# Several distance products in one PSUM bank, closed together by one product of repeated norms

### What is the reference?

```python
def _pairwise_euclidean(a, b):
    aa = jnp.sum(a * a, axis=-1)[:, None]
    bb = jnp.sum(b * b, axis=-1)[None, :]
    return jnp.sqrt(jnp.maximum(aa + bb - 2.0 * (a @ b.T), 0.0))
D = _pairwise_euclidean(small, large)      # 512 x 1024 for each batch
R = _dtw_cost(D)                           # R[i,j] = D[i,j] + min(R[i-1,j], R[i,j-1], R[i-1,j-1])
# the cheapest path is traced back through R, and token i is added to each context position on its way
```

### What was edited?

Products of one piece that fit into one bank together form a group: 512 // width of them, which is 10, 8, 6, 5, 4 and 4 in the six pieces, and a shorter group for what is left of the 33. `groups` lists them (40 groups: 4, 5, 6, 7, 9 and 9), and `place` says in which group and at which column of the bank a product lies. `tiles(g)` now writes all products of a group side by side into bank g % 4, only the first of them with the flag that starts an accumulation, and `close(g)` adds the token norms to all of them with one matrix product, which reads the same four rows once for each product of the group (a step of 0 in its access pattern). There are 40 closings where there were 198.

A bank is written again only when the whole group that it held was read. `prod` counts groups, and VectorE and ScalarE wait for the group of their product; what they read, and how many instructions they run, stays.

At the start TensorE now runs two groups (20 products), the token norms, a third group, then the closings of the three, and then group by group.

```diff
+        groups, place = [], {}
+        for q, (a, z) in enumerate(cuts):
+            per = 512 // (z - a)
+            for k0 in range(0, RB, per):
+                ks = range(k0, min(k0 + per, RB))
+                for k in ks:
+                    place[q * RB + k] = (len(groups), (k - k0) * (z - a))
+                groups.append((q, ks))
+        first_of = [q * RB + ks[0] for q, ks in groups]
...
-                    if n >= 4 + RB:
-                        pe.wait_ge(rectified, n - 3 - RB)
-                    elif n >= 4:
-                        pe.wait_ge(clipped, n - 3)
...
+                    if g >= 4:
+
+                        n = first_of[g - 3]
+                        if n > RB:
+                            pe.wait_ge(rectified, n - RB)
+                        else:
+                            pe.wait_ge(clipped, n)
+                    for k in ks:
+                        c = place[q * RB + k][1]
+                        for h in range(DH):
+                            for b in range(B):
+                                nc.tensor.matmul(ps[g % 4][32 * b:32 * b + 32, c:c + z - a], ctxT[:, b, h, k:PADI:RB],
+                                                 xnT[:, h, b * S + a:b * S + z], start=(h == 0 and k == ks[0]), stop=False,
+                                                 tile_position=(0, 32 * b), skip_group_check=True)
...
+                    row = rows_j[:, a:z]
+                    nc.tensor.matmul(ps[g % 4][:, 0:len(ks) * (z - a)], share[:, :],
+                                     ap_of(row, 0, [row.ap[0], [0, len(ks)], [1, z - a]]), start=False, stop=True,
+                                     skip_group_check=True).then_inc(prod, 1)
...
-                for n in range(4):
-                    tiles(n)
+                tiles(0)
+                tiles(1)
...
+                tiles(2)
                 pe.wait_ge(told, 16)
                 pe.wait_ge(jnormed, 1)
-                for n in range(4):
-                    close(n)
-                for n in range(4, len(cuts) * RB):
-                    tiles(n)
-                    close(n)
+                for g in range(3):
+                    close(g)
+                for g in range(3, len(groups)):
+                    tiles(g)
+                    close(g)
```

More of the change, by code:

```diff
@@ L343, in _, with tiles, close @@
             def _(pe):
-                def tiles(n):
-                    (a, z), k = cuts[n // RB], n % RB
-                    if n >= 4 + RB:
-                        pe.wait_ge(rectified, n - 3 - RB)
-                    elif n >= 4:
-                        pe.wait_ge(clipped, n - 3)
[L351 to L360, removed]
-                for n in range(4):
-                    tiles(n)
+                def tiles(g):
+                    q, ks = groups[g]
+                    a, z = cuts[q]
+                    if g >= 4:
[11 more added lines that the diff above has]
+                                                 tile_position=(0, 32 * b), skip_group_check=True)
+                def close(g):
+                    q, ks = groups[g]
+                    a, z = cuts[q]
+                    row = rows_j[:, a:z]
[4 more added lines that the diff above has]
+                tiles(1)
                 for b in range(B):
@@ L396, in _ @@
                 for k in range(RB):
-                    dve.wait_ge(prod, k + 1)
-                    nc.vector.tensor_scalar(stage[0][:, 0:WIDTHS[0], k], ps[k % 4][:, 0:WIDTHS[0]], norms[:, k:k + 1], 0.0, ALU.add,
+                    g, c = place[k]
+                    dve.wait_ge(prod, g + 1)
+                    nc.vector.tensor_scalar(stage[0][:, 0:WIDTHS[0], k], ps[g % 4][:, c:c + WIDTHS[0]], norms[:, k:k + 1], 0.0, ALU.add,
                                             ALU.max).then_inc(clipped, 1)
@@ L490, in rectify @@
                     a, z = cuts[q]
-                    act.wait_ge(prod, n + 1)
+                    g, c = place[n]
+                    act.wait_ge(prod, g + 1)
                     if k == 0 and q >= 2:
@@ L496, in rectify @@
                                 act.wait_ge(stored[j], 16)
-                    nc.scalar.activation(stage[q % 2][:, 0:z - a, k], ps[n % 4][:, 0:z - a], ACT.Relu,
+                    nc.scalar.activation(stage[q % 2][:, 0:z - a, k], ps[g % 4][:, c:c + z - a], ACT.Relu,
                                          bias=norms[:, k:k + 1]).then_inc(rectified, 1)
```

### Where does the old version spend its time?

The page is one execution under the profiler, slowest core; times in us unless marked ns, Lnnn a source line. Parts: engine busy times, 40 slices in busy tenths (PEclk is TensorE's granted clock), DMA queues, the critical chain, the costliest instruction groups (busy, mean ns, idle before and its releaser), DMA issues. The chain is left out here.

```text
span 2623.7 us, 39283 instructions
## 1 busy us (share of the span) xinstructions
PE 1852.2 (71%) x12876; PEld 1103.4 (42%) x12876; DVE 1653.3 (63%) x6821; ACT 983.9 (37%) x1859; POOL 283.9 (11%) x269
## 2 busy tenths in 40 slices
PE   6999810532648888733979705999999999824884
PEld 3776510102545555431655504444454444222553
DVE  5479999897658888330101145776777776356984
ACT  1355432310016666400202002566666666622331
POOL 2000000000000000022000130000000000024662
PEclk9555555555869999955989957899999999966997
DMA  4111110300010000025031123010100000010000
GB/s 163 44 64 52 58 58 29 100 0 1 21 41 9 9 9 2 1 93 187 24 134 58 38 66 122 1 57 1 57 1 1 25 1 1 1 33 0 0 1 32
DMA packets 60542, 104.94 MB, mean 40 GB/s; under 512 B 7480, under 2 KB 42738, under 8 KB 58702
## 3 DMA queue, kind: packets, MB, share of 16 engines
q1 hardware_dynamic: 42660, 72.92, 8.0%
q10 hardware_dynamic: 14640, 22.28, 2.4%
q0 software_dynamic: 3072, 7.53, 0.9%
HBM read 70.73 MB, written 32.85 MB: 39 GB/s over the span
## 5 line engine op out<-in xcount | busy, mean ns | idle before, releaser
L1078 DVE CUSTOM_DVE_ANT_0 xam_junk<-xam_s,xa_mask_q 128x512 bf16<-128x512 f32 x512 | 339.6, 688 | 170.6 <-PE xam_s L985 169.8
L1151 ACT ACTIVATE xam_exp<-xam_s 128x512 f32<-128x512 f32 x512 | 299.7, 598 | 204.1 <-PE xam_s L1019 197.1
L985 PE MATMUL xam_s<-xa_kT,xa_qT 96*128 96x512 bf16 x512 | 197.8, 389 | 12.6 <-DVE xam_max L1078 11.1
L1016 PE MATMUL xam_s<-xa_qT,xa_kT 99*128 99x512 bf16 x512 | 196.7, 384 | 13.7 <-ACT xam_exp L1151 12.9
L1019 PE MATMUL xam_s<-xa_mask_k,identb 128*128 128x512 bf16 x512 | 195.3, 381 | 0.0
L353 PE MATMUL ps_d<-xnT,ctxT 128*32 128x112 f32 (+4 forms) x3168 | 158.2, 348 | 9.8 <-ACT stage L497 8.6
L430 DVE TENSOR_TENSOR_SCAN cost<-m,cost,dist_chunk 128x33 f32<-128x33 f32 x576 | 164.1, 285 | 0.1
L1078 DVE CUSTOM_DVE_ANT_0 l0m_junk<-l0m_s,l_tri_q 128x128 bf16<-128x128 f32 (+3 forms) x256 | 118.9, 488 | 45.6 <-PE l0m_s L985 42.8
L359 PE MATMUL ps_d<-rows_j,share 4*128 4x112 f32 (+4 forms) x396 | 140.8, 457 | 0.8 <-ACT rows_j L469 0.8
L1600 PE MATMUL ex_up<-ex_xT,ex_w 128*128 128x512 f32 x256 | 122.1, 637 | 22.6 <-DVE ex_xT L1632 13.1
L1030 PE MATMUL xam_o<-xam_exp,xa_vt 128*32 128x512 f32 x1024 | 137.2, 605 | 0.0
(11 more groups left out here) (323 smaller groups left out, 3859.7 us busy)
## 6 DMA issues: line engine op xcount, KB each, us to landing
dist_chunk<-dist SPq DMA_DIRECT2D x36, 264.0 KB
ex_w<-L_ffn_W ACTq DMA_DIRECT2D x8, 1024.0 KB, 15.9
ex_w<-L_ffn_W SPq DMA_DIRECT2D x8, 1024.0 KB, 15.9
xa_mask<-mask_BxSxS_ik SPq DMA_DIRECT2D x4, 2048.0 KB, 11.2
ctx_nat<-ctx ACTq DMA_DIRECT2D x4, 1024.0 KB, 14.3
x_sb<-x SPq DMA_DIRECT2D x2, 2048.0 KB, 12.1
ctxT_d<-ctxT SPq DMA_DIRECT2D x4, 1024.0 KB, 9.0
ctx_rows<-ctx SPq DMA_DIRECT2D x1, 4096.0 KB, 15.3
```

What stands on the lines that cost most here:

```text
L985: nc.tensor.matmul(ps1[n % 2][:, 0:w], qT[0:STK, slot(g, h), qt * P:(qt + 1) * P], kT[0:STK, slot(g, h), f * 512:f * 512 + w], start=True, ...
L1016: nc.tensor.matmul(o[:, q0:512], kT[:, slot(g, h), kt * P:(kt + 1) * P], qT[:, slot(g, h), q0:512], start=True, stop=False)
L1078: nc.vector.tensor_tensor_reduce(junk[:, n % NJ, 0:w], ps1[n % 2][:, 0:w], heads.bias_q(g, qt, f), 1.0, NEG * 4, ALU.add, ALU.max, mx[:, g ...
L1151: nc.scalar.activation(ebuf[at % NE][:, q0:512], ps2[at % 2][:, q0:512], ACT.Exp).then_inc(exped, 1)
```

### How long did it take before?

| | |
|---|---|
| median of three runs | 2625.43 us |
| the profiled execution | 2625.44 us, span 2623.7 us |
| TensorE busy | 1852.2 us, 71% |
| VectorE busy | 1653.3 us, 63% |
| ScalarE busy | 983.9 us, 37% |
| alignment: first distance product to the end of the recurrence | 52 to 474 us of the span |

### What did the forecast say?

TensorE's beat of 1.07 us a product, more than half of it closing, was taken to bound the kernel. Gains of 18.0 + 23.0 = 41.0 us from 2625.44 gave 2584.4, stated as 2584.5 us, range 2578 to 2600.

### Faster or slower?

The kernel now needs 1.5% less time.

The changed kernel takes 2587.76 us (median of four runs, 2585.47 to 2592.88), the kernel before in the same comparison 2628.37 us. The ratio is 0.9847 with a 95% interval of 0.983 to 0.9864. Run again beside the later experiments it took 2588.66 us against 2625.84, ratio 0.9867 (0.9852 to 0.9882). The prediction was 2584.5 us with a range of 2578 to 2600.

The account below looks back on a forecast made before the run.

Parts of the forecast that it names:

- The two terms: In the alignment: 18.0 us from an earlier end of the first piece, 23.0 us from VectorE's waits inside the recurrence.
- the four waits: VectorE's waits inside the recurrence loop, 4.75, 9.57, 7.12 and 1.56 us: all were to go, 23.0 us.
- The first piece: Start of the alignment: the first distance piece's last root was to end at 75.7 instead of 93.76 us, gaining 18.0.
- the rival of an early fall: First piece: TensorE's clock drops during the opening tiles, leaving 6 to 10 us of gain; about 2594 us; chance 0.19.
- the first term: First distance piece: its last root ends 18.0 us earlier, and the store, load and first slot behind it move along.
- the prediction's other reading: First piece: by the skill's rule, tiles without narrow closings keep TensorE at 2.4 GHz until it is done; 2584.5 us.
- The plan of ScalarE: Recurrence: ScalarE's turns, stores and loads take 17.5 us against two chunks, 19.3; fits by 2 to 4 us.
- My upper bound for TensorE: Recurrence, wide pieces at the lower clock: a group of four needs at most 5.5 us, 1.37 per product against 1.61.
- The rival that the waits stay: Recurrence: ScalarE's plan and the landing of stores set the waits, so only the first piece gains; 2607 us; chance 0.09.
- The repeated operand: Wide closings: the 0-step read runs several times slower than a plain row; about 2730 us at four times; chance 0.03.
- the bound from plain rows: Wide closing at the lower clock: 0.70 us plus 1.13 for 336 more columns in two records, priced from the norms' product.
- The stages behind: Everything after the alignment: not touched by the change, taken simply to move up with its earlier end.

Follow-up runs that it names:

- e1: The changed kernel with only the first piece grouped; the other five keep one product to a bank and one closing each; 2610.83 us, ratio 0.9942 to before.
- e2: The changed kernel with only pieces 2 to 6 grouped; the first keeps one product to a bank and 33 closings; 2601.87 us, ratio 0.9905 to before.
- e4: The changed kernel, but from the fourth group on each product has its own narrow closing right behind its tiles; 2621.92 us, ratio 0.9988 to before.
- e5: The changed kernel with the four context stores issued behind the last chunk load of the recurrence; 2585.95 us, ratio 0.985 to before.
- e7: The changed kernel with both edits, the late context stores of e5 and the earlier first closing of e6; 2581.53 us, ratio 0.9835 to before.
- e6: The changed kernel with another start: one group, norms, a second group, two closings, then group by group; 2589.30 us, ratio 0.986 to before.
- e8: The changed kernel run again without edits, on the same chip as the later experiments; 2588.66 us, ratio 0.9867 to before.

### Why was the prediction right?

**The two terms.** 18.0 + 23.0 were forecast, 16.5 + 23.1 came in the profiled executions, and e1 and e2 show that they are separate. The cause of the four waits was TensorE's beat, as argued: with that beat restored in e4 they return, and with it removed only in pieces 2 to 6, in e2, they go.

**The first piece, term by term.** Twenty products: 6.05 us until the norms start where I had 5.4; the 0.74 us stop is the difference. Norms 7.03, as forecast. Ten products: 4.66 instead of 2.8, by the second stop. The wide closing: 1.19 us from its start to the first clip where I had 1.1. The burst: 5.92 us for 33 clips, 0.18 each where I had 0.20. So the term is 1.5 us too large: I took TensorE to run without gaps, which cost 2.5 us; the shorter burst gave 0.7 back, and smaller differences the rest. It had idle time for which nothing in the trace before had a row, as the old beat left room for it.

**The clock.** It stayed at 2.4 GHz through the tiles and the norms, so the rival of an early fall is out, with the 8 to 12 us that it took from the first term. It fell at 74.5 us, after the 1.80 us stop, and the closings got slower (4.07 us for six records; 2.68 in e5). That cost nothing, as VectorE's burst was the longer. In e7, where TensorE had no stop, it was at 2.4 GHz for the whole piece, as the prediction's other reading had it; in the changed kernel and in e5 that reading failed. With the order of e7 and a stop of 2.16 us, e6 fell to 1.2 GHz during that stop (0.50 from 72 to 75 us); e5 fell without such a stop, behind three closings in a row. So no single cause of the fall is shown. Before, being busy 99% of the time did not hold the clock up: narrow closings and tiles in turn ran at 0.53.

**The loop.** The plan of ScalarE fits, with no wait in it and the old 9.65 us a chunk (35 chunks in 337.7 us). My upper bound for TensorE, 1.37 us a product in the wide pieces, held. A group of four in the fifth piece of the changed kernel, at 1.2 GHz:

```profile
256.71 3.22 PE L368 MATMUL ps_d<-xnT,ctxT 128*32 128x112 f32 x64 [7.80 <-ACT stage L518]
259.86 1.86 PE L376 MATMUL ps_d<-rows_j,share 4*128 4x448 f32 x2
```

(259.86 + 1.86 - 256.71) / 4 = 1.25 us, against the earlier trace rows with 1.61; and TensorE had waited 7.80 us for ScalarE to empty the bank, so the roles are exchanged. The rival that the waits stay is out.

**The repeated operand.** Read ten times over, the row costs nothing more: two records of 448 columns take 1.86 us at 1.2 GHz, near (just above) the 1.83 that the bound from plain rows had for 0.70 us and 336 more columns. That rival is out.

**The stages behind.** That they only move up is not quite so: the part behind the last scan took 2152.3 us before and 2147.9 after, and 2147.7 to 2156.0 over all profiled kernels here, with the same instructions. Why it varies stays open; it hides effects of some 4 us either way, which is why the piece's own time from its first tile tells more than the medians.

### What carries over to other kernels?

Where a small product closes each large one on another part of the array, look at the share of the beat that it takes: here it was 0.58 of 1.07 us for 48 columns, and 0.70 of 1.61 for 112. One closing for ten products cost as much as about three of the old ones (1.70 us at 1.2 GHz in e8), so that about seven of ten are saved. Putting the closings in a row gives part of it, widening them the rest; deeper buffers alone gave nothing here. And when a stream gets denser, look again at DMA that stood harmlessly beside it.

### What did the runs show that was not expected?

In a dense stream of small products TensorE can stop with only "issue" as the reason: 0.67 to 2.45 us at a time in the first piece of seven of the kernels here, but not in that of e7. The places of the stops and the packets of instructions ahead of them point to the loading of its own instructions. Moving 4 MB of stores that nobody needs soon, and nothing else, took the longest stop away; the shorter one came without them too.

A narrow closing in a row costs 0.43 us at 1.2 GHz with 48 columns and 0.45 with 64, so its columns are not what it takes time for; the weight loads, which PEld runs there without a gap, are the likely price.
